# Attention in 32-row strips of the projections, with the maximum added by a six-row matmul

## What was changed

The weights of query and key are laid out with 16 zero columns behind each head's 16, so that a projection of 128 columns holds four heads, each at the start of a 32-row strip. There are six such projections for a batch where there were three. Scores are plain fp32 matmuls over a strip's 16 rows, straight from the evicted projections: the split into parts, the write to DRAM, the stacks and the reads back are gone. The maxima are turned by TensorE into rows of each strip, and a float32r matmul over six rows adds them to the scores. Two matmuls on different strips stand next to each other where two heads are treated together (`max_pair`, and `scores` with `also`). The weighing takes four heads at a time, with the four strips of the accumulator one after the other. The class queries of both batches are treated together, and the class key's scores come out of twelve small matmuls. Memory fills on GpSimd for the padding, scratch tiles of their own and other PSUM banks go with it.

```diff
...
-        qk_dram = nc.dram_tensor("qk_dram", (B, 2, D, 3, N), F32, kind="Internal").ap()
...
-            def write_qk(b, i):
...
-                    sp.dma_start(bass.AP(qk_dram.tensor, dst[0], dst[1:] + [[1, piece]]),
-                                 qk_part[:, i, 0:1 + both, :].rearrange("p k n -> p (k n)").bitcast(F32))\
-                        .then_inc(s(f"qk_out{b}_{i // 2}"), 16)
...
-            def stack_qk(b, group):
...
-                sp.wait_ge(s(f"qk_out{b}_{group}"), 32 * (2 - group))
-                heads = slice(EARLY, NH) if group else slice(0, EARLY)
-                for i, stack in enumerate((q_stack, k_stack)):
-                    rows = qk_dram[b, i, heads.start * HD:heads.stop * HD, :, :]
-                    sp.dma_start(stack[0:3 * HD, b, heads, :].bitcast(F32),
-                                 rows.rearrange("(h d) k n -> (d k) h n", d=HD))\
-                        .then_inc(s(f"stack_in{b}_{group}"), 16)
...
-            def maxima_rows(b):
-                for part in range(2):
-                    sp.wait_ge(s("v_nm") if part else s("a_nm"), b + 1)
-                    sp.dma_start(q_stack[MAXROW + part:MAXROW + part + 1, b, :, 0:TOK].bitcast(F32),
-                                 nm_part[:, b, part, :].bitcast(F32))\
-                        .then_inc(s(f"nm_in{b}"), 16)
...
+            def proj(n):
+                what, b, j = ORDER[n]
...
+                if j == 0:
                     pe.wait_ge(s("a_xhi"), 2 * (b + 1))
...
+                if what == "qk":
+                    cols = slice(column_of(j) * P, (column_of(j) + 1) * P)
+                    project(bank[:, n % PROJB, 0:N], w_att(cols), x_of(b, slice(0, N)), False,
+                            2 * (b + 1) if j == 0 else None)\
+                        .then_inc(s("t_proj"), 1)
+                else:
+                    for c in range(CHUNKS):
+                        ins = project(bank[:, n % PROJB, c * D:(c + 1) * D], w_att(VCOLS),
+                                      x_of(b, slice(c * P, (c + 1) * P)), True)
+                    ins.then_inc(s("t_v"), 1)
...
+            def key_scores():
...
+                for b in range(B):
+                    for c in range(CHUNKS):
+                        at = (CHUNKS * b + c) * NH
+                        for i in range(TILES):
+                            ins = pe.matmul(bank[:, KEYB, at:at + NH], qkt[:, b, i, c * P:(c + 1) * P],
+                                            cls_block[:, 1, i * STRIP:i * STRIP + NH], start=(i == 0), stop=(i == TILES - 1))
+                ins.then_inc(s("t_keyscores"), 1)
...
+            def strip(h):
+                return slice(STRIP * (h % 4), STRIP * (h % 4) + HD)
+            def score_max(into, b, h, c):
+                rows = strip(h)
+                return pe.matmul(bank[:, into, c * TOK:(c + 1) * TOK], qkt[rows, b, h // 4, c * P:(c + 1) * P],
+                                 qkt[rows, b, TILES + h // 4, 0:TOK], start=True, stop=True)
...
+            def max_pair(h):
+                for j in range(2):
+                    max_ready(0, h + j)
                 for c in range(CHUNKS):
...
+                    for j in range(2):
+                        ins = score_max(PAIRB[(h + j) % len(PAIRB)], 0, h + j, c)
+                        if c:
+                            ins.then_inc(s("t_formax"), 1)
+            def max_one(h):
+                max_ready(1, h)
+                for c in range(CHUNKS):
+                    ins = score_max(RINGB[h % len(RINGB)], 1, h, c)
+                ins.then_inc(s("t_formax"), 1)
...
+            def turn_maxima(b):
...
+                pe.wait_ge(s("v_keyarg"), b + 1)
+                for c in range(CHUNKS):
+                    pe.transpose(bank[0:NH, NMB[b], TOK + c * P:TOK + (c + 1) * P], keyarg[:, b, c, :], ident[:])
+                for c in range(CHUNKS):
+                    ins = pe.transpose(bank[:, NMB[b], c * P:(c + 1) * P], nm_rows[:, b, c, :].bitcast(F32), ident[:])
+                ins.then_inc(s("t_nm"), 1)
...
+            def scores(b, h, also=None):
+                n = NH * b + h
...
+                if n >= SCORE:
+                    pe.wait_ge(s("a_exp"), n - SCORE + 1)
+                if also is not None:
+                    max_ready(1, also)
+                rows = strip(h)
+                six = slice(rows.start, rows.start + 2 * TILES)
                 for c in range(CHUNKS):
+                    dst = bank[:, n % SCORE, c * TOK:(c + 1) * TOK]
+                    pe.matmul(dst, qkt[rows, b, TILES + h // 4, c * P:(c + 1) * P], qkt[rows, b, h // 4, 0:TOK],
+                              start=True, stop=False)
+                    if also is not None:
+                        most = score_max(RINGB[also % len(RINGB)], 1, also, c)
+                    ins = pe.matmul(dst, take_row[six, h // 4:h // 4 + 1].to_broadcast([2 * TILES, P]),
+                                    neg_t[six, b, :], start=False, stop=True)
+                ins.then_inc(s("t_scores"), 1)
+                if also is not None:
+                    most.then_inc(s("t_formax"), 1)
...
+            def weigh(b, g):
...
+                pe.wait_ge(s("a_clskey"), b + 1)
...
+                else:
+                    pe.wait_ge(s("v_attn_t"), 3 * b + g)
+                pe.matmul(bank[:, ACC, 0:TOK], v_block[:, 4 * g:4 * g + 4, :].rearrange("p j m -> p (j m)"),
+                          clskey_probs[:, b, :], start=True, stop=False, skip_group_check=True)
+                pe.wait_ge(s("a_exp"), n + 4)
                 for c in range(CHUNKS):
...
+                    for j in range(4):
+                        h = 4 * g + j
+                        ins = pe.matmul(bank[STRIP * j:STRIP * j + HD + 1, ACC, 0:TOK], vals[:, b, c, h, :],
+                                        probs[:, (NH * b + h) % PT_RING, c, :], start=False, stop=(c == CHUNKS - 1),
+                                        skip_group_check=True)
+                        if c == CHUNKS - 1:
+                            ins.then_inc(s("t_pv"), 1)
...
-                    ins = pe.matmul(bank[32 * j:32 * j + HD + 1, ACC_OF[b][g], 0:TOK], vals[:, b, c, h, :],
-                                    probs[:, h % PT_RING, c, :], start=False, stop=(c == CHUNKS - 1),
-                                    skip_group_check=True)
-                ins.then_inc(s("t_pv"), 1)
...
-            proj_qk(0, 0)
-            proj_qk(0, 1)
-            proj_qk(0, 2)
+            for n in range(6):
+                proj(n)
             turn(1)
-            proj_v(0)
-            for i in range(QKT):
-                proj_qk(1, i)
-            proj_v(1)
-            cls_scores(0)
-            for u in range(UNITS):
-                scores_for_max(0, u)
-                if u == 3:
-                    cls_scores(1)
+            proj(6)
+            proj_vcls()
+            max_pair(0)
+            for n in range(7, 10):
+                proj(n)
+            max_pair(2)
+            for n in range(10, 12):
+                proj(n)
+            max_pair(4)
+            for n in range(12, 14):
+                proj(n)
+            max_pair(6)
+            key_scores()
+            max_pair(8)
+            max_pair(10)
+            for h in range(3):
+                max_one(h)
             turn_maxima(0)
-            for u in range(AHEAD):
-                scores_for_max(1, u)
-            for h in range(NH + 2):
-                if h < NH:
-                    scores(0, h)
-                else:
-                    scores(1, h - NH)
-                if AHEAD + 2 * h < UNITS:
-                    scores_for_max(1, AHEAD + 2 * h)
-                if h >= 2:
-                    weigh(0, h - 2)
-                if AHEAD + 2 * h + 1 < UNITS:
-                    scores_for_max(1, AHEAD + 2 * h + 1)
+            for h in range(NH):
+                scores(0, h, h + 3 if h + 3 < NH else None)
+                if h == 0:
+                    cls_scores()
+                if h == 2:
+                    cls_turn()
                 if h == 4:
-                    turn_maxima(1)
-                    cls_turn(0)
-                if h == 6:
-                    cls_weigh(0)
-                if h == 10:
-                    cls_row(0)
-            for h in range(2, NH + 2):
-                if h < NH:
-                    scores(1, h)
-                if h == 2:
+                    cls_weigh()
+                if h == 5:
+                    weigh(0, 0)
+                if h == 7:
+                    cls_row()
+                if h == 9:
+                    weigh(0, 1)
+            turn_maxima(1)
+            for h in range(NH):
+                scores(1, h)
+                if h == 1:
+                    weigh(0, 2)
+                if h == 3:
                     turn_attn(0)
-                if h >= 2:
-                    weigh(1, h - 2)
-                if h == 4:
-                    cls_turn(1)
-                if h == 6:
-                    turn(2)
```

(232 more changed lines are left out.)

424 lines of the change are left out of this document (180 added, 244 removed).

## The computation

```python
h = tok(x); h = concat([cls_tok, h], axis=1)          # (2, 257, 192)
x = layernorm(h)
q, k, v = (x @ Wq.T + bq, x @ Wk.T + bk, x @ Wv.T + bv)  # each (2, 12, 257, 16)
attn = softmax(q @ k.T / 4)                            # (2, 12, 257, 257)
h = h + attn @ v
h = h + ffn(layernorm(h))                              # 2 of 8 experts per token, and a shared one
```

## Where the time went without the edit

| | |
|---|---|
| time, median of 3 | 173.27 us (172.06 to 175.13) |
| the profiled execution | 173.69 us, its span 171.8 us |
| TensorE busy | 143.4 us (83%) |
| VectorE busy | 87.5 us (51%) |
| ScalarE busy | 52.4 us (30%) |
| GpSimd busy | 48.4 us (28%) |
| exponentials, ScalarE, L580 | 24 of 597 ns |
| maxima of two score rows, VectorE, L1216 | 24 of 687 ns |
| chain that ended last, DMA's share | 23% |
| of it `qk_dram<-qk_part` and `k_stack<-qk_dram` | 9% and 7% |

### One profiled run, no edit

How to read it: one execution, slowest core, us unless ns; L and a number is a source line. 1 busy time by engine, 2 the same in 40 slices (tenths; PEclk the granted TensorE clock), 3 DMA queues, 4 the chain that set the end, 5 groups by cost and what they waited for, 6 DMA issues and landing times.

```text
span 171.8 us, 2237 instructions
## 1 busy us (share of the span) xinstructions
PE 143.4 (83%) x753; PEld 99.1 (58%) x753; DVE 87.5 (51%) x240; ACT 52.4 (30%) x107; POOL 48.4 (28%) x85
## 2 busy tenths in 40 slices
PE   0398999588910996289999999999998998999993
PEld 0275775467800554277343444445567898999971
DVE  0785971798901557187102100714227655866584
ACT  2564743123102010023113143244253745121100
POOL 2587930100006997000000000000048800685000
PEclk9999999978985555555555699999999999999999
DMA  4999202975847583400000000000000000001001
GB/s 122 279 312 303 77 19 68 396 303 190 166 81 136 177 177 79 111 0 0 0 0 5 0 4 0 0 0 0 2 4 0 0 0 6 0 0 46 0 4 48
DMA packets 9083, 13.39 MB, mean 78 GB/s; under 512 B 1820, under 2 KB 6576, under 8 KB 8944
## 3 DMA queue, kind: packets, MB, share of 16 engines
q1 hardware_dynamic: 8464, 12.95, 26.7%
q0 software_dynamic: 320, 0.20, 0.5%
q10 hardware_dynamic: 288, 0.10, 0.3%
HBM read 10.37 MB, written 2.77 MB: 76 GB/s over the span
## 4 chain that ended last, share of the span: by engine, by line
PE 64%; DMA 23%; DVE 5%; SPq 3%; ACT 2%; issue 1%; DVEq 0%
PE bank L650 16%; PE bank L864 15%; DMA qk_dram<-qk_part 9%; DMA arena<-in_idx 7%; PE bank L948 7%; DMA k_stack<-qk_dram 7%; PE bank L839 6%; PE bank L814 3%; PE bank L676 3%; PE bank L664 2%; PE bank L859 2%; SPq L328 1%; DVE negmax L1216 1%; PE bank L896 1%; PE bank L741 1%
## 5 line engine op out<-in xcount | busy, mean ns | idle before, releaser
L864 PE MATMUL bank<-arena,vals 128*17 128x256 f32 x96 | 28.2, 434 | 0.0
L814 PE MATMUL bank<-k_stack,q_stack 48*128 48x258 f32 x48 | 15.4, 476 | 12.3 <-DMA k_stack<-qk_dram 11.8
L650 PE MATMUL bank<-xt,wf_hi 128*128 128x258 f32 x108 | 24.1, 299 | 0.5 <-DVE arena L1308 0.5
L580 ACT ACTIVATE arena<-bank 128x512 f32<-128x512 f32 x24 | 14.3, 597 | 31.7 <-PE bank L839 31.7
L814 PEld LDWEIGHTS bank<-k_stack,q_stack 48*128 48x128 f32 x48 | 11.6, 313 | 17.0 <-DMA k_stack<-qk_dram 12.8
L1216 DVE TENSOR_REDUCE negmax<-bank 128x2 f32<-128x514 f32 x24 | 15.2, 687 | 10.8 <-PE bank L814 10.8
L429 POOL TENSOR_TENSOR arena<-ggrp 128x48 f32<-128x48 f32 x2 | 0.5, 266 | 67.6 <-DVE ggrp L1294 67.6
L650 PE MATMUL bank<-xt,wf_lo 128*128 128x258 f32 x72 | 19.5, 283 | 0.0
L650 PEld LDWEIGHTS bank<-xt,wf_hi 128*128 128x128 f32 x108 | 17.9, 189 | 1.3 <-DVE arena L1308 1.0
L664 PE MATMUL bank<-q_stack,k_stack 128*96 128x512 f32 x32 | 11.6, 494 | 7.7 <-DVE q_stack L1093 7.7
L864 PEld LDWEIGHTS bank<-arena,vals 128*17 128x17 f32 x96 | 7.8, 104 | 12.1 <-issue 5.8
(11 more groups left out here) (163 smaller groups left out, 228.9 us busy)
## 6 DMA issues: line engine op xcount, KB each, us to landing
arena<-in_w_ff SPq DMA_DIRECT2D x4, 578.0 KB, 5.4
qk_dram<-qk_part SPq DMA_DIRECT2D x6, 258.0 KB, 3.1
arena<-in_idx SPq DMA_DIRECT2D x1, 1024.0 KB
arena<-in_w_down SPq DMA_DIRECT2D x1, 864.0 KB, 8.5
qk_dram<-qk_part SPq DMA_DIRECT2D x6, 129.0 KB, 3.0
q_stack<-qk_dram SPq DMA_DIRECT2D x2, 387.0 KB, 6.6
k_stack<-qk_dram SPq DMA_DIRECT2D x2, 387.0 KB, 12.3
arena<-in_w_l SPq DMA_DIRECT2D x1, 576.0 KB, 8.7
```

The costliest lines, as they stand in the source:

```text
L580: nc.scalar.activation(probs[:, h % PT_RING, :, :].rearrange("p k n -> p (k n)"), bank[:, SCORE[b][h % len(SCORE[b])], :], ACT.Exp).then_i ...
L650: ins = pe.matmul(dst, lhs, rhs, start=(n == 0), stop=(n == len(PASSES) - 1))
L814: ins = pe.matmul(bank[:, MAXB[b][u % len(MAXB[b])] + j, 0:N], q_stack[0:MAXK, b, h, c * P:(c + 1) * P], k_stack[0:MAXK, b, h, :], start=T ...
L864: ins = pe.matmul(bank[32 * j:32 * j + HD + 1, ACC_OF[b][g], 0:TOK], vals[:, b, c, h, :], probs[:, h % PT_RING, c, :], start=False, stop=( ...
```

## A guess before measuring

TensorE was taken as the bound, first waiting for data, then at low clock. At full clock, 73 us from 41.5 us start feed-forward near 115; its 48 us give a span near 161, time 162 us, range 149 to 175.

## Timing with the edit

The kernel is slower: 208.16 us (median of 4, 205.49 to 210.67) against 173.66 us (median of 4) for the kernel before. The ratio is 1.20, with a 95% interval from 1.188 to 1.212. 162 us was forecast.

A forecast was written before the change was run, and what follows sets the result against it.

The forecast's parts named there:

- the way to the other side: Scores of batch 0 and part of batch 1: 16-row matmuls leave TensorE at half clock, some 20 us, giving 182 us; chance 0.13.
- The sum starts where attention started before: Start of attention: the sum runs from 41.5 us, where batch 0's write to DRAM started in the kernel before.
- The terms of the sum are at full clock: Attention from 41.5 us: every stretch counted at TensorE's full clock, 73 us, so the feed-forward layer starts near 115 us.
- 8, 9 and 9: Ahead of the scores: remaining projections 8 us, maxima 9, class-key scores with turning the maxima and waiting for them 9.
- The scores, the weighing and the class queries behind them, 47 us by the sum: Later attention: batch 0's scores with batch 1's maxima 15 us, batch 1's scores 15, weighing 8, class queries, transposes and gate 9.
- The trip to DRAM and back goes: Batch 0's projections: the trip, 41.5 to 71.8 us, is removed whole, and with it the idle stretch before the low clock.
- Pairs on different row strips overlap: Score matmuls: row strips overlap for pairs, which no row showed; without it about 12 us more.
- The weighing falls from 23 to 8 us: Weighing, four column strips in turn: overlap cuts 48 times 0.49, 23 us, to about 8 us.

## Looking back

### Why the prediction was wrong

The kernel was forecast at 162 us, against 173 us before, and took 208.16 us. Of the 34.5 us lost, 17.5 us come from the pick matmuls of the embedding, which lost their float32r type and which the forecast did not look at, and for the rest the runs point to TensorE at half clock through attention, which the forecast had named as the way to the other side and given a chance of 0.13. The forecast's own sum is some 2 us short, which plays no part here: 41.5, 73 and 48 us make a span of 162.5 us, not 161.

- *The sum starts where attention started before.* This step failed first. It took the embedding to be untouched, and the change touched it: the one-hot and pixel tiles had been views of the float32r stacks, and as tiles of their own they were made in plain fp32. Four of the 32 pick matmuls of 512 columns then take 3.44 us in the chain, where they had taken 0.93 us; the pick's busy time on TensorE went from 11.6 to 31.1 us and attention started 20.3 us later. With float32r put back in these two tiles alone the kernel took 190.64 us instead of 208.16 us.
- *The terms of the sum are at full clock.* This step failed too: with the picks put back the kernel was still 28.6 us above the forecast and 16.6 us above the kernel before. Up to the first scores the sum held: from the first projection it had about 32 us (5.8 us ahead of where it starts, then 8, 9 and 9), and 30.0 us were measured. The scores, the weighing and the class queries behind them, 47 us by the sum, took 69.9 us (85.9 to 155.8 us). But for some 3 us the clock was at 1.2 GHz from 77 us to the start of the feed-forward layer, with TensorE busy for 65.2 of the 71 us from 84 to 155 us. It did not fall through waiting: it fell with TensorE busy without a gap, 0.7 us into 16-row matmuls for the maxima that follow the class key's small scores, and with the idle gap at the maxima removed it fell all the same (190.00 us). With the scores and maxima contracted over all 128 rows, and every wait kept, it stayed at 2.4 GHz over most of the scores, but the strips' overlap was lost and the kernel took 202.53 us. With 32 rows for 16 it stayed low (188.98 us); with two more strips filled beside batch 1's scores it came up, and four heads with their weighing went from 7.45 to 5.86 us. What the half clock costs in all no run measured; two estimates bound it. At most: 65.2 us of work at a mean clock of 0.52 would be 34 us at full clock, so up to 31 us, if ScalarE's 24 exponentials of 598 ns do not set the pace instead. Taken off 190.64 us that gives 160 us, near the forecast, so that the other terms of the sum need not have been wrong. At least: pieces of the chain that ran alike at both levels, six weighings (1.84 us at half clock, 0.99 at full) and three pieces of the class queries and one of transposes (7.8 us with the picks alone put back, 4.25 with 128 rows), make about 9 us, without the scores. So by these rows the clock accounts for some 9 of the 28.6 us above the forecast, and it can account for all of them; that it does is argued. The 16.6 us are no measure of it, since the kernel before ran at half clock too, from 50 to 97 us.
- *The way to the other side: the 16-row matmuls keep the half clock, 20 us, 182 us.* The mechanism is the one that came, and it lasted over both batches and not over a part. Whether 20 us was the right size stays open, with 9 to 31 us estimated. It was given 0.13, where the row of before with 10 busy us of 10 at half clock already showed that being busy is not enough.
- *The trip to DRAM and back goes.* Right: DMA's share of the chain that ended last fell from 23% to 2%, and no transfer stands between projections and scores.
- *Pairs on different row strips overlap.* Right: four fp32 matmuls of 256 columns end in 1.06 us at full clock.
- *The weighing falls from 23 to 8 us.* Right at full clock, where eight matmuls in four strips took 0.99 us, six times 5.9 us; at the half clock that came they took 1.84 us, 11 us in all.

The Trainium skill, TensorE: Matmul & The Clock Gate, Part 1, tells the clock as a matter of busy against idle: activity releases the throttle, and a gap brings it back. This case's trace does not agree with that as it stands: TensorE was granted half its clock with 5.00 busy us of 5.00, and all of it with 128 rows in the same matmuls and the same waits. That filled rows alone decide is not shown either: in the kernel before, the same kinds of work ran at both levels, as told below.

### What to carry to other kernels

When a tile that others borrowed is removed, look up the type that the borrowers get: a matmul operand that loses float32r made its matmuls cost nearly four times as much here, far from where the change was meant to act. Score matmuls on a few rows overlapped here, but the clock did not hold under them; read the granted clock, not the busy share. Filling more strips at the same time brought the clock up here; doing it with work that is needed was not tried. Take a sum at full clock for a stretch of small contractions only beside one at half clock.

### What the runs showed of the hardware

The clock fell under continuous work and rose without a change in the waits, as told above. That 96 dense float32r matmuls of 128 rows, four ahead of each head's scores, did not raise it was not expected either: the kernel with them took 229.27 us. And in the kernel before, a stretch mostly of weighing and 50-row scores ran at half clock, and the next one at full clock, both with hardly any idle time:

```profile
84.00:97.00 13.00, 13.00 (x36) 4.96 (x35) 2.04 (x7) 2.64 (x5) 0.00 (x0) 0.50 0.01 2
97.50:110.00 12.50, 12.41 (x56) 5.61 (x56) 2.40 (x8) 5.07 (x9) 0.00 (x0) 0.99 0.01 1
```

So what a stretch runs does not settle its clock alone; what else does stays open.

A small copy of VectorE waited long for GpSimd. In the kernel after, a copy of 24 elements on 128 partitions took 2.29 us while GpSimd split weights, and ended with that instruction:

```profile
80.79 2.29 DVE L1272 CAST nm_rows<-negmax 128x24 fp32r<-128x24 f32 x1
...
80.58 2.46 POOL L359 TENSOR_TENSOR wf_lo<-arena,wf_hi 128x1156 fp32r<-128x1156 f32 x1
```

With the split moved behind it, both of its executions took 0.18 us:

```profile
L1273 DVE CAST nm_rows<-negmax x2: 179/180/182, 65.3 to 101.0; 128x24 fp32r<-128x24 f32 x2
```

The Trainium skill, SBUF — State Buffer, section "SBUF: two separate sides", says that VectorE and GpSimd share a port pair: whichever starts first holds it for a whole instruction, where VectorE's is in a two-port mode or has two SBUF inputs, and the other waits. The trace agrees, 2.29 us against 0.18 us; that this copy ran in such a mode no run shows. The maxima that VectorE read from PSUM in the same stretch kept their 0.68 us.
